# Attention: GpSimd adds four exponential steps into one sum, TensorE multiplies half as many sums with ones

**Profiler page.** One profiled execution on the slowest core, in us unless ns is written; L12 is line 12 of the kernel. 1 busy time (PEld: TensorE's weight loads), 2 busy tenths in 40 slices (PEclk: granted clock), 3 DMA queues, 4 the chain that ended last, 5 costly groups with the idle time before them and its releaser, 6 DMA issues. The chain is left out here.

```text
span 5044.6 us, 78265 instructions
## 1 busy us (share of the span) xinstructions
PE 4255.1 (84%) x20420; PEld 1764.0 (35%) x20420; DVE 3297.5 (65%) x6598; ACT 2376.7 (47%) x4441; POOL 2882.2 (57%) x1680
## 2 busy tenths in 40 slices
PE   1899999999999999999869994868887878788887
PEld 0222222222222222222247742324444444444443
DVE  5666666666666666666400181268888888888887
ACT  0355655555565555566500153324444444444444
POOL 0356665655665655566612221147777777777776
PEclk9799999999999999999989997989999999999999
DMA  4111111111111111111076677969999999999998
GB/s 165 42 39 49 43 37 43 50 48 40 41 52 31 48 50 43 43 43 43 18 293 255 226 293 225 245 235 367 380 373 372 382 372 383 377 373 379 379 379 331
DMA packets 299424, 956.66 MB, mean 190 GB/s; under 512 B 40992, under 2 KB 74400, under 8 KB 282576
## 3 DMA queue, kind: packets, MB, share of 16 engines
q0 software_dynamic: 165888, 604.05, 31.4%
q1 hardware_dynamic: 133200, 348.78, 20.7%
HBM read 797.39 MB, written 104.43 MB: 179 GB/s over the span
## 5 line engine op out<-in xcount | busy, mean ns | idle before, releaser
L529 DVE TENSOR_REDUCE nmx<-mring 128x1 f32<-128x512 f32 x2048 | 1306.0, 678 | 786.5 <-PE mring L628 786.0
L391 POOL TENSOR_TENSOR psum<-pr 128x2048 f32<-128x2048 f32 x256 | 1159.3, 4529 | 885.3 <-ACT pr L489 885.3
L1344 POOL DMA_INDIRECT gat<-gather_table,idc x1152 | 1329.7, 1154 | 433.7 <-issue 347.0
L489 ACT ACTIVATE pr<-ering 128x512 f32<-128x512 f32 x2048 | 1147.7, 597 | 838.5 <-PE ering L648 833.8
L1460 PE MATMUL pac<-smt,wds 128*128 128x512 f32 x2304 | 1099.1, 622 | 25.6 <-ACT smt L1359 25.6
L648 PE MATMUL ering<-qs,ks 98*128 98x512 f16 x2048 | 785.8, 388 | 78.2 <-ACT pr L489 47.6
L628 PE MATMUL mring<-ks,qs 96*128 96x512 f16 x2048 | 785.1, 391 | 49.0 <-DVE nmx L529 47.0
L1359 ACT COPY smt<-ptr 128x512 f32<-128x512 f32 x576 | 335.5, 582 | 845.9 <-PE ptr L1472 845.0
L1412 DVE SCALAR_TENSOR_TENSOR pbb<-gat,wtc,pa 128x256 f32<-128x256 f32 x1152 | 510.9, 479 | 254.3 <-ACT pa L1369 222.5
L1472 PE MATMUL ptr<-cst,sm 128*128 128x128 f32 x2304 | 370.5, 286 | 321.4 <-DVE sm L1426 320.0
L1460 PEld LDWEIGHTS pac<-smt,wds 128*128 128x128 f32 x2304 | 437.5, 200 | 487.3 <-issue 447.3
(11 more groups left out here) (129 smaller groups left out, 2613.8 us busy)
## 6 DMA issues: line engine op xcount, KB each, us to landing
toep<-toe SPq DMA_DIRECT2D x32, 2048.0 KB, 7.5
gather_table<-pix SPq DMA_DIRECT2D x64, 512.0 KB, 8.4
va<-v_pixel_major SPq DMA_DIRECT2D x40, 512.0 KB, 14.0
gat<-gather_table,idc POOLq DMA_INDIRECT x1152, 6.3
xs<-xa SPq DMA_DIRECT2D x16, 1024.0 KB, 4.8
xin<-xa SPq DMA_DIRECT2D x16, 1024.0 KB, 5.9
qs<-qkh SPq DMA_DIRECT2D x256, 64.0 KB, 2.0
ks<-qkh SPq DMA_DIRECT2D x256, 64.0 KB, 2.0
```

The costliest lines, as they stand in the source:

```text
L391: gp.tensor_tensor(psum[:, k % 2, :, :].rearrange("p h n -> p (h n)"), pr[:, m, :, :].rearrange("p h n -> p (h n)"), pr[:, m + 1, :, :].re ...
L489: act.activation(pr[:, step % NT, n % HQ, :], ering[n % 2][:, :], ACT.Exp).then_inc(s_e, 1)
L529: dve.tensor_reduce(nmx[:, g, n // CH, n % CH:n % CH + 1], mring[n % 3][:, :], AX.X, ALU.max, negate=True).then_inc(s_mf, 1)
L1344: gp.indirect_dma_start(gat[:, r, :, :].rearrange("p q c -> p (q c)"), None, tab, bass.IndirectOffsetOnAxis(ap=idc[:, e, u:u + 1], axis=0) ...
```

**Starting point.**

- time, median of three runs: 5043.22 us
- time of the profiled execution: 5046.74 us
- its span: 5044.6 us
- TensorE busy: 4255.1 us (84%)
- VectorE busy: 3297.5 us (65%)
- ScalarE busy: 2376.7 us (47%)
- GpSimd busy: 2882.2 us (57%)
- mean granted clock of TensorE, share of full speed: 0.956

**Computes.**

```python
Ba, Na = (B * AREA, N // AREA)                 # 16 areas of 1024 pixels
q, k, v = (qkv[:, :, :HEAD_DIM], qkv[:, :, HEAD_DIM:2 * HEAD_DIM], qkv[:, :, 2 * HEAD_DIM:])
scale = HEAD_DIM ** (-0.5)                     # 8 heads of 32
attn = jnp.einsum('bhdn,bhdm->bhnm', q, k) * scale
attn = jax.nn.softmax(attn, axis=-1)
out = jnp.einsum('bhdm,bhnm->bhdn', v, attn)
```

**Patch.** Four steps are added into one sum by three additions: steps one and two into psum, then the third and then the fourth added in place, each as soon as its exponentials are there. TensorE multiplies half as many sums with ones, in every eighth slot, from slot 14 of the half-area on. A new semaphore orders the second and third addition. The slots of the denominators' copy and reciprocal, and the places of GpSimd's other work, are moved along.

```diff
@@ -249,7 +249,7 @@
             s_fin, s_yo = sem("s_acc_copied"), sem("s_yo")
             s_out, s_vout = [sem("s_att_out0"), sem("s_att_out1")], sem("s_v_out")
             s_pn, s_dv = sem("s_pool_norm"), sem("s_dve_chain2")
-            s_pa = sem("s_pair_added")
+            s_pa, s_p3 = sem("s_pair_added"), sem("s_third_added")
             s_den, s_dn, s_rc = sem("s_den"), sem("s_den_copied"), sem("s_recip")
             s_vs = sem("s_vstd")
 
@@ -263,13 +263,14 @@
             SLOTS = NT * HQ
             STEPS = NT * CH
             SUMS = STEPS // 2
-            CSUMS = SUMS // CH
-            DEN_AT = 8
+            QUADS = SUMS // 2
+            CQ = QUADS // CH
+            DEN_AT = 14
             NUM_SLOT = (SLOTS // CH + 1, 1)
-            DEN_SLOT = (DEN_AT + 4 * (CSUMS - 1) + 1, DEN_AT + 4 * (SUMS - 1) + 1 - SLOTS)
+            DEN_SLOT = (DEN_AT + 8 * (CQ - 1) + 1, DEN_AT + 8 * (QUADS - 1) + 1 - SLOTS)
             RP = 4
-            Y_SUM = (6, 2)
-            QL_SUM = 3
+            Y_SUM = (2, 0)
+            QL_SUM = 1
             STK = 16 * 6 * HQ
             E0 = 1024
 
@@ -381,16 +382,23 @@
                         gp.wait_ge(s_pn, j * KC + KC)
                         gp.sem_inc(s_xn, 1)
 
-                    def add_pair(i, g, k):
-
-                        gp.wait_ge(s_e, i * (HG * EXN) + (E0 + g * EXN + (k + 1) * 2 * HQ))
+                    def add_quad(i, g, k):
+
+                        total = psum[:, k % 2, :, :].rearrange("p h n -> p (h n)")
+                        part = [pr[:, (4 * k + x) % NT, :, :].rearrange("p h n -> p (h n)") for x in range(4)]
+                        gp.wait_ge(s_e, i * (HG * EXN) + (E0 + g * EXN + (4 * k + 2) * HQ))
                         if k >= 2 or g or not isinstance(i, int) or i:
-                            gp.wait_ge(s_den, i * (HG * SUMS) + (g * SUMS + k - 1))
+                            gp.wait_ge(s_den, i * (HG * QUADS) + (g * QUADS + k - 1))
                         gp.sem_inc(s_gate, 1)
-                        m = 2 * k % NT
-                        gp.tensor_tensor(psum[:, k % 2, :, :].rearrange("p h n -> p (h n)"),
-                                         pr[:, m, :, :].rearrange("p h n -> p (h n)"),
-                                         pr[:, m + 1, :, :].rearrange("p h n -> p (h n)"), ALU.add).then_inc(s_pa, 1)
+                        gp.tensor_tensor(total, part[0], part[1], ALU.add).then_inc(s_pa, 1)
+                        gp.wait_ge(s_e, i * (HG * EXN) + (E0 + g * EXN + (4 * k + 3) * HQ))
+                        gp.wait_ge(s_pa, i * (HG * SUMS) + (g * SUMS + 2 * k + 1))
+                        gp.sem_inc(s_gate, 1)
+                        gp.tensor_tensor(total, total, part[2], ALU.add).then_inc(s_p3, 1)
+                        gp.wait_ge(s_e, i * (HG * EXN) + (E0 + g * EXN + (4 * k + 4) * HQ))
+                        gp.wait_ge(s_p3, i * (HG * QUADS) + (g * QUADS + k + 1))
+                        gp.sem_inc(s_gate, 1)
+                        gp.tensor_tensor(total, total, part[3], ALU.add).then_inc(s_pa, 1)
 
                     def split(j, g, t):
 
@@ -415,9 +423,9 @@
                     def body(i, odd, first, last):
                         for g in range(HG):
                             before = (i, 0, 1) if g else (i - 1, 1, 1)
-                            for k in range(SUMS):
-                                add_pair(i, g, k)
-                                if k == 1 and g == 0 and not last:
+                            for k in range(QUADS):
+                                add_quad(i, g, k)
+                                if k == 0 and g == 0 and not last:
                                     gp.wait_ge(s_v, i * NT + NT)
                                     gp.sem_inc(s_gate, 1)
                                     normalise(i + 1)
@@ -465,7 +473,7 @@
 
                     def copy_den(i, g, c):
                         n = g * CH + c
-                        act.wait_ge(s_den, i * (HG * SUMS) + (g * SUMS + (c + 1) * CSUMS))
+                        act.wait_ge(s_den, i * (HG * QUADS) + (g * QUADS + (c + 1) * CQ))
                         if n >= 2 or not isinstance(i, int) or i:
                             act.wait_ge(s_yo, i * (HG * CH) + (n - 1))
                         act.copy(dnm[:, c, :], den[:, :]).then_inc(s_dn, 1)
@@ -663,12 +671,12 @@
 
                     def denominators(i, g, k):
 
-                        pe.wait_ge(s_pa, i * (HG * SUMS) + (g * SUMS + k + 1))
-                        if k % CSUMS == 0 and (g or k or not isinstance(i, int) or i):
-                            pe.wait_ge(s_dn, i * (HG * CH) + (g * CH + k // CSUMS))
+                        pe.wait_ge(s_pa, i * (HG * SUMS) + (g * SUMS + 2 * k + 2))
+                        if k % CQ == 0 and (g or k or not isinstance(i, int) or i):
+                            pe.wait_ge(s_dn, i * (HG * CH) + (g * CH + k // CQ))
                         for h in range(HQ):
                             mm = pe.matmul(den[HD * h:HD * h + HD, :], ones[:, :], psum[:, k % 2, h, :],
-                                           start=k % CSUMS == 0, stop=k % CSUMS == CSUMS - 1,
+                                           start=k % CQ == 0, stop=k % CQ == CQ - 1,
                                            tile_position=(0, HD * h))
                         mm.then_inc(s_den, 1)
 
@@ -687,12 +695,12 @@
                                 if g == 0:
                                     for t in share(slot, *V_AT, NT):
                                         v_tile(i, t)
-                                if slot % 4 == 0:
-                                    k = (slot - DEN_AT) // 4
+                                if (slot - DEN_AT) % 8 == 0:
+                                    k = (slot - DEN_AT) // 8
                                     if k >= 0:
                                         denominators(i, g, k)
                                     elif not (first and g == 0):
-                                        denominators(*before, k + SUMS)
+                                        denominators(*before, k + QUADS)
                                 pair(1)
                                 if not last:
                                     for n in share(slot, *QK_AT, QKN):
@@ -715,7 +723,7 @@
                     max_transpose(0, 0, False)
                     over_areas(pe, body)
                     weigh(NA - 1, 1, STEPS - 1)
-                    for k in range((SLOTS - DEN_AT) // 4, SUMS):
+                    for k in range((SLOTS - 1 - DEN_AT) // 8 + 1, QUADS):
                         denominators(NA - 1, 1, k)
```

**Outcome.** Run time went down by 1.5%.

The kernel after the change takes 4966.32 us, the median of four runs (4962.92 to 4976.78), against 5045.85 us before, also of four (5036.81 to 5051.45): a ratio of 0.9848, 95% interval 0.9826 to 0.9869, or 80 us gained. The execution that was profiled is the slowest of the four after, 4976.78 us, so the two traces differ by 70 us only.

A forecast was written before the change was run, and what follows sets the result against it. TensorE was taken as the bound of the attention stage: 128 groups removed at 0.84 us each gave 108 us, less 8 us for VectorE, about 100 us gained, for a forecast of 4943 us, range 4905 to 4990.

The forecast's parts named there:

- TensorE as the bound, and the saved work on its path: Attention stage: TensorE busy 370.75 of 400 us, in program order, so each removed group stood ahead of the next scores.
- The worth of a group: Each of 128 removed groups of matmuls with ones: 0.84 us likelier, 1.00 us at most; 108 us, upper end 128.
- the wait at the value tiles: Some groups stand among value tiles, where TensorE waits 0.68 us for VectorE anyway; part of the 8 us taken off.
- VectorE's term: 8 us off the gain, for the wait at value tiles and VectorE holding back more max matmuls.
- GpSimd at 88% with its additions rarely late: Attention stage: GpSimd busy 336 of about 383 us with 384 additions for 256; neither sums nor buffers should end waits often.
- the last half-area: End of the attention stage; the prediction gave it no time of its own.
- The turns of the loop over the areas: Six places where the loop over areas turns; the prediction gave them no time.
- The places of the groups: TensorE asks for a sum 14 slots after its first; last exponential after 8, leaving four to six for a 4.53 us addition.
- the predicted 108 - 8: Total gain: 128 groups at 0.84 us, 108 us, less 8 us for VectorE, about 100 us.

**Why the prediction was right, and where it was off.**

The change makes the kernel 80 us faster (5045.85 to 4966.32 us). The main cause is that TensorE, which works in program order, is rid of 128 of its 256 groups of matmuls with ones: with every second group left out of the kernel before, and nothing else, the time fell by 86.0 us (5043.56 to 4957.60). The prediction was 100 us, 4943 us, in a range of 4905 to 4990. The way and the mechanism were right; that the time came so near is partly luck, as several terms were off and in part cancelled.

TensorE as the bound, and the saved work on its path: this held. Its groups with ones fell from 278.9 to 137.3 us.

The worth of a group: the prediction took 0.84 us, from the distances of two neighbouring steps (128 x 0.84 = 108 us), and took off 8 us for VectorE, for the wait at the value tiles and for max matmuls held back. VectorE's term is the one that was mis-sized. The wait at the value tiles did not change (50.0 and 50.2 us); the max matmuls are what VectorE holds back, in and behind the slots with reciprocals, where it works without a gap. The groups left out alone were worth 0.67 us each; in the kernel whose reciprocals were cut to 8 of 128 columns they were worth 0.94 us, 120.7 us in all. VectorE's share is the difference, 34.7 us in place of 8.

The one step that the prediction timed shows how this was missed. The step with the group took 4.15 us and the one ahead of it, without, 3.31. But the next step, again without a group, took 4.43 us (1014.64 to 1019.07), 0.80 of them in a wait for VectorE. From TensorE's timeline of the kernel before:

```profile
1018.17 0.39 PE L628 MATMUL mring<-ks,qs 96*128 96x512 f16 x1 [0.80 <-DVE nmx L529]
...
1019.07 1.07 PE L660 MATMUL acc<-pr,vt 128*32 128x512 f32 x8
```

The windows view of these two steps together, with the group and the step behind it (length, then busy time of TensorE, its weight loads, VectorE, ScalarE and GpSimd, granted clock, DMA), and of the same two steps in the kernel where this very group is left out:

```profile
1010.49:1019.07 8.58, 7.67 (x42) 1.84 (x41) 8.58 (x14) 4.54 (x9) 4.54 (x1) 1.00 0.00 0
```

```profile
979.31:987.90 8.59, 6.86 (x35) 1.77 (x34) 8.59 (x14) 4.45 (x9) 4.52 (x1) 1.00 0.01 2
```

8.58 us with the group, 8.59 without: VectorE is busy all of the time in both, so this group was worth nothing, and it was the one priced at 0.84 us. The groups elsewhere were worth about 1 us. In a half-area without value tiles, four groups less took 2.1 us off (67.7 to 65.6 us from one transpose of the maxima to the next), as two of the four stand among reciprocals; in one with value tiles 3.1 us (77.7 to 74.6).

GpSimd at 88% with its additions rarely late: the share came out as said (347.14 of 400 us, 87%), and in the middle of the stage the lateness is small. What I missed, a term put at nothing, is the last half-area: it has no maxima, its slots are short, and GpSimd, with three additions of 4.53 us a sum, sets the pace there. With the third and fourth addition cut to 8 columns the kernel took 4945.72 us, 20.6 less. In the two profiled executions the stretch between the last transpose of the maxima and the next stage is 18.1 us shorter by it, and the stage ahead of that 9.3 us. The wait for the very last sum alone is 7.81 us.

The turns of the loop over the areas, a second term put at nothing: TensorE's idle time there, without a wait that the profile shows, rose from 19.8 to 34.7 us. With only every second group left out of the kernel before it was 19.1, so it came with the rest of the change; why is open.

The places of the groups: the prediction asked only whether the sums would be ready by the new slots. The places alone are worth much: the kernel before with its groups, copies and reciprocals two slots later took 4996.35 us against 5043.56, 47.2 us less, with the same work. With the move a group stands just ahead of each of the two slots of a half-area in which TensorE had waited for VectorE, and the same two steps that took 8.58 us above took 7.35, again with one group in them:

```profile
995.92:1003.27 7.35, 7.32 (x43) 1.85 (x42) 7.12 (x12) 4.92 (x10) 4.53 (x1) 1.00 0.00 0
```

The change has its four groups of a half-area elsewhere, and keeps these waits: its max matmuls wait 47.6 us, 47.0 before. Four groups with two of them in those places were not tried. Run by run: half the groups left out, 5043.6 to 4957.6 (-86); half the groups, in the change's slots, with GpSimd's third and fourth additions cut, 4945.7 (12 less, in which new places, longer turns and a lighter GpSimd are not separated); GpSimd's full additions, 4966.3 (20.6 more). So against the predicted 108 - 8 the runs have 120.7 for the groups, 34.7 off for VectorE, 12 more, and 20.6 off for GpSimd: 77 us.

The waits that stand out in the trace after, 43.7 us at the transpose of the maxima, are a poor guide to the loss: with the transpose one slot later they fell to 1.4 us, and the time fell by 13.6 us; the waits for exponentials rose by 14.9 us and those for GpSimd by 8.5 instead. The half-areas that became clearly shorter are those with a turn, where the idle time fell back from 34.7 to 18.5 us; the cause of that was not tried either.

With the reciprocals cut to 8 columns and nothing else, the kernel before gained 71 us, while the waits of the max matmuls that it removed came to 45 us. The distances between starts close most of this: from one transpose of the maxima to the next the half-areas fell from 67.7 to 65.7 us and from 77.7 to 75.7, 2.0 us in each, some 62 us over 31. Idle time, counted from modelled ends, shows only part of what a held-up matmul costs.

**What to carry to other kernels.**

The price of work on the engine that sets the pace is read over a whole period, not in one step: find the stretches in which a second engine works without a gap, for there the saved time only becomes a wait for it, however low that engine's average (65% here). The group that was timed for the forecast stood in such a stretch and was worth nothing, while others were worth 1 us. Where work is taken out of an in-order stream, its place matters as well as its amount; moving the same work by two slots was worth 47 us here. Work given to an engine with room on average should be checked where its neighbours have less to do than usual, here in the last half-area: there its own pace becomes the kernel's (18.1 us here).

**What the runs showed of the hardware.**

A reciprocal of 128 x 128 float32 takes VectorE 0.94 us and one of 128 x 8 takes 0.19 (VectorE's groups in the kernel with small reciprocals, and the timeline above):

```profile
L550 DVE RECIPROCAL dnm<-dnm 128x8 f32<-128x8 f32 x256 | 48.3, 192 | 63.2 <-ACT dnm L471 63.2
```

That is an estimate of (941 - 192) / 120 = 6.2 ns a column, while a maximum over 512 columns, with four times the input, takes 0.68 us (677 ns on average after the change).

At each of the six turns of the loop over the areas TensorE stands idle without a wait that the profile shows, 3.62 us before (at 620.77 us) and 5.39 us after the change (at 602.20 us), and then runs at half clock for some microseconds. TensorE's timeline and the windows view (the last columns are granted clock, DMA share, GB/s) of the kernel after:

```profile
602.20 0.60 PE L656 MATMUL ering<-qs,ks 98*128 98x512 f16 x1 [5.39 <-issue]
```

```profile
600.00:602.20 2.20, 0.01 (x1) 0.01 (x1) 0.00 (x0) 0.00 (x0) 2.20 (x1) 0.73 0.05 22
602.20:607.40 5.20, 5.20 (x12) 2.41 (x12) 2.07 (x3) 2.09 (x4) 5.03 (x2) 0.50 0.02 5
608.80:614.00 5.20, 4.53 (x24) 2.18 (x22) 3.00 (x5) 2.77 (x5) 0.14 (x1) 1.00 0.00 0
```

The granted clock falls while TensorE is idle (0.73 on average in the last 2.2 us of it), is 0.50, which is 1.2 GHz of 2.4, in the 5.2 us of work that follow, and 1.00 from 608.80 us on. The Trainium skill, page "TensorE: Matmul & The Clock Gate", part 1, section "What's actually happening", names these two levels and says that activity releases the lower one; the trace agrees, as the engine was idle before the fall and busy throughout the 5.2 us before the rise. A half-area with such a turn takes some 8 us more than its like after the change (about 82.7 against 74.6 us), and some 6 before (about 83.5 against 77.7), six times in the kernel; with the transpose one slot later it was about 6 again. Why the turn takes longer with the change was not tried.
